# Mamba stage: six of sixteen products with C on GpSimd, the gate behind the third scan, rings of six and five buffers

## What was changed

States 3 and 7 join the states whose product with C is made by GpSimd. The gate of the step before moves from behind the first scan to behind the third. The dBu ring grows from four to six buffers, the ring of products from four to five, and both are now indexed over all steps. The softplus works in place: `ratio` is kept in `sqr[0]` and `lp` in `u`, so two buffers go, and `squares` waits for `lp` of the step before.

```diff
--- before.py
+++ after.py
@@ -57,10 +57,11 @@
 
     STEPS = LAYERS * NB
     UNIT = TOK + 1
-    RING = 4
+    RING = 6
+    ST = 5
     CHUNK = 4
     NCHUNK = NS // CHUNK
-    BY_POOL = (1, 5, 9, 13)
+    BY_POOL = (1, 3, 5, 7, 9, 13)
 
     wi = [sb(f"wi{k}", [P, 2 * HALF * P], F32) for k in range(2)]
     cwb = sb("cwb", [P, TAPS, HALF * P], F32)
@@ -84,16 +85,14 @@
     mx = [sb(f"mx{q}", [P, HALF, TOK], F32) for q in range(2)]
     u = [sb(f"u{q}", [P, HALF, TOK], F32) for q in range(2)]
     sqr = [sb(f"sqr{i}", [P, HALF, TOK], F32) for i in range(NQ)]
-    ratio = sb("ratio", [P, HALF, TOK], F32)
     shifts = sb("shifts", [P, NQ + 1], F32)
-    lp = sb("lp", [P, HALF, TOK], F32)
     dt = [sb(f"dt{q}", [P, HALF, TOK], F32) for q in range(2)]
     dtx = [sb(f"dtx{q}", [P, HALF, TOK], F32) for q in range(2)]
     bcf = [sb(f"bcf{q}", [2 * NS, TOK], F32) for q in range(2)]
     Bb = [sb(f"Bb{g}", [P, CHUNK, TOK], F32) for g in range(NCHUNK)]
     Cb = [sb(f"Cb{g}", [P, CHUNK, TOK], F32) for g in range(NCHUNK)]
     dbu = [sb(f"dbu{i}", [P, HALF * UNIT], F32) for i in range(RING)]
-    st = [sb(f"st{i}", [P, HALF * UNIT], F32) for i in range(RING)]
+    st = [sb(f"st{i}", [P, HALF * UNIT], F32) for i in range(ST)]
     yz = sb("yz", [P, HALF, TOK], F32)
 
 
@@ -239,7 +238,7 @@
             def y_mm(n, i):
                 pe.wait_ge(s["pmul" if i in BY_POOL else "cmul"], products(n, i, i in BY_POOL))
                 for h in range(HALF):
-                    mm = pe.matmul(PY[:, h, used(n):TOK], ident[:], STH[i % RING][:, h, used(n):TOK],
+                    mm = pe.matmul(PY[:, h, used(n):TOK], ident[:], STH[(n * NS + i) % ST][:, h, used(n):TOK],
                                    start=False, stop=(i == NS - 1))
                 mm.then_inc(s["y_mm"], 1)
 
@@ -352,7 +351,7 @@
 
             def decay_of_dt(n):
                 act.wait_ge(s["spread"], n * 4 + 4)
-                after(act, s["lp"], n - 1)
+                after(act, s["dt"], n - 1)
                 a(u[n % 2][:], ab[:], ACT.Exp, scale=-1.0).then_inc(s["u"], 1)
 
             def copy_z(n, h):
@@ -363,6 +362,7 @@
             def squares(n, which):
                 act.wait_ge(s["u"], n + 1)
                 after(act, s["ratio"], n * (NQ - 1))
+                after(act, s["lp"], n)
                 for i in which:
                     a(sqr[i][:], u[n % 2][:], ACT.Square, bias=shifts[:, i:i + 1]).then_inc(s["sqr"], 1)
 
@@ -445,13 +445,11 @@
 
             def log1p(n):
                 dve.wait_ge(s["lead"], n + 1)
-                after(dve, s["lp"], n)
-                left = sqr[0]
+                ratio = sqr[0]
                 for i in range(1, NQ):
                     after(dve, s["ratio"], n * (NQ - 1) + i - 1)
-                    v.scalar_tensor_tensor(ratio[:], sqr[i][:], LOG1P[i][1], left[:], ALU.add,
+                    v.scalar_tensor_tensor(ratio[:], sqr[i][:], LOG1P[i][1], ratio[:], ALU.add,
                                            ALU.mult).then_inc(s["ratio"], 1)
-                    left = ratio
 
             def scan(n, i):
                 dve.wait_ge(s["dA"], n * NS + (i + 1))
@@ -459,17 +457,17 @@
                 x = DA[i % 2][:, :UNIT + TOK]
                 h = x
                 if i in BY_POOL:
-                    after(dve, s["y_mm"], n * NS + i - RING + 1)
-                    h = st[i % RING][:, :UNIT + TOK]
-                v.tensor_tensor_scan(h, x, dbu[i % RING][:, :UNIT + TOK], 0.0, ALU.mult, ALU.add).then_inc(s["scan"], 1)
+                    after(dve, s["y_mm"], n * NS + i - ST + 1)
+                    h = st[(n * NS + i) % ST][:, :UNIT + TOK]
+                v.tensor_tensor_scan(h, x, dbu[(n * NS + i) % RING][:, :UNIT + TOK], 0.0, ALU.mult, ALU.add).then_inc(s["scan"], 1)
 
             def cmul(n, i):
                 if i % CHUNK == 0:
                     dve.wait_ge(cl[i // CHUNK], 16 * (n + 1))
-                after(dve, s["y_mm"], n * NS + i - RING + 1)
+                after(dve, s["y_mm"], n * NS + i - ST + 1)
                 dve.wait_ge(s["scan"], n * NS + (i + 1))
                 t = used(n)
-                v.tensor_tensor(STH[i % RING][:, :, t:TOK], DAH[i % 2][:, :, t:TOK],
+                v.tensor_tensor(STH[(n * NS + i) % ST][:, :, t:TOK], DAH[i % 2][:, :, t:TOK],
                                 bcast(Cb[i // CHUNK][:, i % CHUNK, t:], 1, HALF), ALU.mult).then_inc(s["cmul"], 1)
 
             def gate(n):
@@ -489,7 +487,7 @@
 
                 more, far = n + 1 < STEPS, n + 2 < STEPS
                 return {
-                    0: lambda: gate(n - 1) if n else None,
+                    2: lambda: gate(n - 1) if n else None,
                     6: lambda: normed(n + 2) if far else None,
                     7: lambda: residual(n - 1) if n else None,
                     9: lambda: log1p(n + 1) if more else None,
@@ -524,11 +522,11 @@
             def softplus(n, part):
                 if part == 0:
                     gp.wait_ge(s["ratio"], (n + 1) * (NQ - 1))
-                    gp.tensor_tensor(lp[:], u[n % 2][:], ratio[:], ALU.mult).then_inc(s["lp"], 1)
+                    gp.tensor_tensor(u[n % 2][:], u[n % 2][:], sqr[0][:], ALU.mult).then_inc(s["lp"], 1)
                 elif part == 1:
                     after(gp, s["dA"], (n - 1) * NS)
                     gp.wait_ge(s["lp"], n + 1)
-                    gp.tensor_tensor(dt[n % 2][:], lp[:], mx[n % 2][:], ALU.add).then_inc(s["dt"], 1)
+                    gp.tensor_tensor(dt[n % 2][:], u[n % 2][:], mx[n % 2][:], ALU.add).then_inc(s["dt"], 1)
                 else:
                     after(gp, s["dbu"], (n - 1) * NS)
                     gp.wait_ge(s["dt"], n + 1)
@@ -545,14 +543,14 @@
                 if i % CHUNK == 0:
                     gp.wait_ge(bl[i // CHUNK], 16 * (n + 1))
                 after(gp, s["scan"], n * NS + i - RING + 1)
-                gp.tensor_tensor(DBUH[i % RING][:, :, :TOK], dtx[n % 2][:], bcast(Bb[i // CHUNK][:, i % CHUNK, :], 1, HALF),
+                gp.tensor_tensor(DBUH[(n * NS + i) % RING][:, :, :TOK], dtx[n % 2][:], bcast(Bb[i // CHUNK][:, i % CHUNK, :], 1, HALF),
                                  ALU.mult).then_inc(s["dbu"], 1)
 
             def multiply(n, i):
                 gp.wait_ge(cl[i // CHUNK], 16 * (n + 1))
                 gp.wait_ge(s["scan"], n * NS + (i + 1))
                 t = used(n)
-                h = STH[i % RING][:, :, t:TOK]
+                h = STH[(n * NS + i) % ST][:, :, t:TOK]
                 gp.tensor_tensor(h, h, bcast(Cb[i // CHUNK][:, i % CHUNK, t:], 1, HALF), ALU.mult).then_inc(s["pmul"], 1)
 
             for i in range(RING):
```

## The program it belongs to

```python
xi, z = split(x @ ip_w.T)                       # 256 channels each
xi = silu(conv1d_causal(xi, taps=4) + cb)
dt, B, C = split(xi @ xp_w.T)
dt = softplus(dt @ dtp_w.T + dtp_b)
dA  = exp(dt[..., None] * A)                     # A = -exp(A_log), 16 states
dBu = dt[..., None] * B[:, :, None, :] * xi[..., None]
h_t = dA_t * h_(t-1) + dBu_t                     # for each channel and state
y_t = sum over the 16 states of h_t * C_t
y = (y + xi * D) * silu(z)
out = y @ op_w.T                                 # h = h + out
```

## Where the time went without the edit

| | |
|---|---|
| time, median of 3 (lowest to highest) | 5026.52 us (5025.15 to 5029.66) |
| profiled execution: its time, its span | 5029.44 us, 5027.6 us |
| PE, DVE, ACT, POOL busy over the span | 86%, 72%, 62%, 59% |
| DVE, POOL busy in 2000 to 2500 us (mamba) | 445.24, 426.40 of 500 us |
| ACT, PE busy in 2000 to 2500 us | 344.16, 380.48 of 500 us |
| granted TensorE clock in 2000 to 2500 us | 0.92 |

### Its profile

How to read it: one execution, slowest core, us unless ns; L and a number is a source line. 1 busy time by engine, 2 the same in 40 slices (tenths; PEclk the granted TensorE clock), 3 DMA queues, 4 the chain that set the end, 5 groups by cost and what they waited for, 6 DMA issues and landing times. The chain is left out here.

```text
span 5027.6 us, 63957 instructions
## 1 busy us (share of the span) xinstructions
PE 4313.5 (86%) x18792; PEld 2713.6 (54%) x18792; DVE 3628.7 (72%) x4593; ACT 3092.6 (62%) x7020; POOL 2979.4 (59%) x2190
## 2 busy tenths in 40 slices
PE   6777777877777777777776999999999899999998
PEld 3444444444444444455553666666666366666663
DVE  4988888888888988888886655555556355555563
ACT  5666666666666666666665556666655366666553
POOL 4888888888888888888885333444433034444330
PEclk7999999999999999999997999999999999999999
DMA  4333333333333333333331000000000000000000
GB/s 141 129 125 127 127 127 135 123 126 127 127 134 121 127 125 125 129 134 131 137 136 59 17 15 1 1 1 0 1 7 2 30 1 0 0 0 0 7 0 17
DMA packets 88463, 360.93 MB, mean 72 GB/s; under 512 B 11424, under 2 KB 18496, under 8 KB 88224
## 3 DMA queue, kind: packets, MB, share of 16 engines
q1 hardware_dynamic: 88224, 358.23, 20.0%
HBM read 353.47 MB, written 4.72 MB: 71 GB/s over the span
## 5 line engine op out<-in xcount | busy, mean ns | idle before, releaser
L242 PE MATMUL banks<-st,ident 128*128 128x320 f32 (+1 forms) x4096 | 1381.6, 473 | 526.3 <-POOL st L556 373.4
L548 POOL TENSOR_TENSOR dbu<-dtx,Bb 128x640 f32<-128x640 f32 x1024 | 1552.3, 1545 | 0.1
L242 PEld LDWEIGHTS banks<-st,ident 128*128 128x128 f32 x4096 | 818.8, 210 | 1037.9 <-POOL st L556 491.4
L384 ACT ACTIVATE banks<-dt,aneg 128x320 f32<-128x320 f32 x2048 | 990.9, 521 | 474.9 <-DVE st L472 445.7
L464 DVE TENSOR_TENSOR_SCAN banks<-banks,dbu 128x641 f32<-128x641 f32 x768 | 1145.1, 1491 | 135.5 <-ACT banks L384 122.3
L1252 POOL TENSOR_TENSOR pb_s<-pb_s,rc_s 128x512 f32<-128x512 f32 x512 | 521.4, 1039 | 793.1 <-DVE rc_s L1209 793.1
L1203 DVE TENSOR_REDUCE nmx_s<-banks 128x2 f32<-128x512 f32 x512 | 329.7, 686 | 536.6 <-PE banks L1031 536.6
L472 DVE TENSOR_TENSOR st<-banks,Cb 128x640 f32<-128x640 f32 (+1 forms) x768 | 606.8, 790 | 66.2 <-PE banks L242 0.5
L1146 ACT ACTIVATE pb_s<-banks,nmx_s 128x256 f32<-128x256 f32 x1024 | 470.9, 472 | 250.8 <-DVE nmx_s L1203 250.8
L556 POOL TENSOR_TENSOR st<-st,Cb 128x640 f32<-128x640 f32 (+1 forms) x256 | 403.2, 1575 | 338.3 <-DVE st L464 338.3
L936 POOL TENSOR_TENSOR pb_x<-pb_x,rc_x 128x1024 f32<-128x1024 f32 x96 | 182.5, 1901 | 373.6 <-DVE rc_x L883 373.6
(11 more groups left out here) (146 smaller groups left out, 6301.5 us busy)
## 6 DMA issues: line engine op xcount, KB each, us to landing
Bb<-scratch SPq DMA_DIRECT2D x256, 640.0 KB, 3.8
Cb<-scratch SPq DMA_DIRECT2D x256, 640.0 KB, 3.8
scratch<-bcf SPq DMA_DIRECT2D x64, 40.0 KB, 3.4
hT<-in_xT SPq DMA_DIRECT2D x1, 2048.0 KB, 9.0
cwb<-in_cw SPq DMA_DIRECT2D x8, 256.0 KB
out_xT<-hT SPq DMA_DIRECT2D x8, 256.0 KB, 2.1
wi<-in_wi SPq DMA_DIRECT2D x4, 256.0 KB
weights<-in_L_qT SPq DMA_DIRECT2D x1, 512.0 KB, 4.1
```

What stands on the lines that cost most here:

```text
L242: mm = pe.matmul(PY[:, h, used(n):TOK], ident[:], STH[i % RING][:, h, used(n):TOK], start=False, stop=(i == NS - 1))
L384: e = a(DAH[i % 2][:, h, :TOK], dt[n % 2][:, h, :], ACT.Exp, scale=aneg[layer(n) % 2][:, h, i:i + 1])
L548: gp.tensor_tensor(DBUH[i % RING][:, :, :TOK], dtx[n % 2][:], bcast(Bb[i // CHUNK][:, i % CHUNK, :], 1, HALF), ALU.mult).then_inc(s["dbu"], 1)
```

## Measured

New time over old: 1.0402, so slower.

The changed kernel takes 5228.0 us (median of four, 5225.1 to 5236.43) against 5027.05 us, a ratio of 1.0402 with a 95% interval of 1.0384 to 1.042: 201 us more, 3.1 us for each of the 64 steps on average. Counted from gate to gate in the two traces, the first 48 steps grew by 3.7 us each and the 16 of the last layer by 1.7 us.

A forecast was written before the change was run, and what follows sets the result against it. VectorE's order of scans and products bounds the 41.8 us step. Saving 1.6 plus 1.5 us, less 1 to 1.5 us after log1p, leaves about 2 us; 48 steps at 2.1 and 16 at 1.7 give 128 us: 4900 us (4845 to 4970).

The forecast's parts named there:

- puts the gate where TensorE should be done, another 1.5 us: Mamba step, VectorE's gate: moved later, it no longer waits for the last product of the step before, saving 1.5 us a step.
- The two products given to GpSimd, forecast at 1.6 us a step: Mamba step: two products of 0.82 us leave VectorE, saving 1.6 us a step; GpSimd's 23 operations become 25.
- The second place: After log1p: state 7's late product delays the second convolution matmul, silus and decay 10; the 0.56 us wait grows 1 to 1.5 us.
- GpSimd would not become the limit: GpSimd's 25 operations fill about 38 to 39 us a step; its 5.2 us wait for scans holds the 3.3 us more.
- softplus in place costs nothing: Softplus, written in place: it frees memory only.
- the rings just keep up: The enlarged rings of dBu and products should just keep up; no size given.
- The way to the slower side that I named: GpSimd's two products slow it and ScalarE's chain, late products hold the ring of states: +0.7 us a step, 5070 us; slower 0.06.

## Review

### Why the prediction was wrong

I forecast 4900 us (4845 to 4970), faster with a chance of 0.90. It is 5228 us, 4.0% slower.

**The main cause is the gate behind the third scan.** With the gate alone put back behind the first scan the changed kernel takes 5061 us, 167 of 201 us less; with the gate alone moved, the kernel before goes from 5028 to 5240 us (one execution). The gate multiplies the sum of the step before with silu(z). TensorE's product of `xi` with diag(D), which opens the new sum (the diag product), and the sums wait for it. Behind them in TensorE's list stands the z product, behind that ScalarE's copy of z, and behind the copy in ScalarE's list the decay of state 3. VectorE came to the scan of state 3 on average 5.6 us before its decay, once in every step.

**The step of the prediction that failed** is "puts the gate where TensorE should be done, another 1.5 us". It looked at what the gate waits for and not at what waits for the gate. The first half was right: the gate's wait on TensorE, 1.5 us a step, went away entirely. But in place of 1.5 us saved, the late gate alone cost 3.3 us a step (213 us over 64 steps), because the chain from the gate to the decay of state 3 is no shorter than before and less work covers it. In the kernel before, two products (states 0 and 2) and two scans (1 and 2), 4.5 us of work, lay between the gate and scan 3, and in one step of its trace the decay came just as they ended; in the changed kernel only one product of 0.8 us lies there.

**TensorE's clock made the new wait longer.** In a step of the changed kernel TensorE sat idle for 5.26 us until the gate was through, and the granted clock over the next 7 us was 0.64, a mix of the 1.2 and 2.4 GHz levels; in the kernel before it was idle for 0.92 us and the clock 1.00. From the start of the diag product to the end of the z product it took 5.7 us instead of 3.0 us, so in that step 2.7 of the 6.4 us of wait are the lower clock. That step is one of the longer ones: from 500 to 2400 us the same stretch took 4.8 us in the mean instead of 2.9 us, after 2.7 us without work instead of 0.9 us, so some 1.9 us of a mean wait of 5.6 us go with the slower matmuls. By these means the late gate would still cost about 2.2 us a step at the clock of before (an estimate: 5.6 less 1.9, less the 1.5 us saved at the gate). No run holds the clock up with the gate late, so its share of the 201 us is not measured; the late gate with the z products ahead of the diag product and the copies behind the decay of state 3 shows neighbouring steps with waits of 2.66 us at a clock of 1.00 and 5.56 us at 0.74. The Trainium skill, "TensorE: Matmul & The Clock Gate", Part 1, says that the array's clock is gated by how busy it has been of late, between two levels; this trace agrees.

**The path is longer than the one link.** With the z products put ahead of the diag product the kernel with the late gate takes 5093 us, not the 4940 us that I then expected, and moving the copies too changes nothing (5094 us). ScalarE's norm, ahead of the decay of state 5, waits for the mean square, which TensorE makes after three sums behind the gate: 239 us of waits from 100 to 2500 us in the latter run, 11 us in the kernel before.

**The two products given to GpSimd, forecast at 1.6 us a step, brought nothing either.** Done alone they make the kernel slower: 5064 us, ratio 1.0076 (1.0059 to 1.0092). Each saved product turned into a wait. In a step of the changed kernel with the gate put back, scan 4 waits 1.24 us for its decay instead of 0.30 us, since VectorE no longer has the product of state 3 ahead of it and ScalarE is no sooner. The second place was forecast: the second convolution matmul behind the late product of state 7 was to hold ScalarE's silus and the decay of state 10, so that the wait after log1p would grow by 1 to 1.5 us. The trace has this: TensorE's convolution stands behind the sum of state 7, which starts as GpSimd's product ends, and from the start of log1p to scan 10 it is 5.29 us instead of 4.30 us. Only the wait itself did not grow (0.45 us against 0.56 us), since log1p grew into it. With the gate's wait 0.3 us longer, 0.94 + 0.99 + 0.3 - 1.65 is 0.6 us a step, or 38 us over 64 steps, against 34 us measured with the gate put back. These are readings of one step, but the means agree: from 500 to 2000 us the idle time ahead of all scans grew by 0.8 us a step, log1p by 1.2 us and the gate's wait by 0.3 us, less 1.65 us for the products, 0.6 us again. The missed term is the first: I took every saved 0.82 us of VectorE for time, where ScalarE's decay ended the wait already.

**log1p grew from 3.7 to 5.0 us a step, which I had not forecast.** It is not the writing in place: that alone leaves the time at 5028 us (1.0004, 0.9994 to 1.0013) and the operations at a mean of 1.23 us. It comes with the six products alone, where the first of the three operations takes 2.24 us on average instead of 0.82 us, and in one step of its trace GpSimd no longer pauses there. The Trainium skill, "SBUF — State Buffer", section "SBUF: two separate sides", says that a VectorE operation with two SBUF inputs and a GpSimd operation that reads SBUF take turns at one pair of ports. The trace agrees: these operations and GpSimd's stretch where they meet (GpSimd's product from 1.53 to 2.12 us), while VectorE's product with C, which reads one input from PSUM, stays at 0.82 us. Most of this growth is hidden: with the gate put back, scan 10 still waits 0.45 us for its decay after log1p. This is read from the trace; no run with six products keeps log1p short.

**Right were** the reading that GpSimd would not become the limit (it still waits 233 us of 1900 us for scans, and 110 us with the gate put back) and that softplus in place costs nothing. That the rings just keep up is nearly so: with six products and the early gate VectorE waits about 0.5 us a step more for dBu, with rings of four as with six and five. The way to the slower side that I named, GpSimd's late products holding the ring of states at +0.7 us a step and 5070 us, has nearly the time that the six products take alone (5064 us). The nearness is luck in good part: a late product was a cause, but VectorE waited for no buffer of that ring in that run. Neither way gave 5228 us.

### What to carry to other kernels

Before an operation that waits is moved later, follow what waits for it, through the in-order list of each engine, until the chain comes back to the engine that you want to relieve; the time from the move to that point must still be covered by other work. Work taken from the busiest engine is worth only what the engine feeding it can follow: look at what ends its wait just behind the place where the work was. A moved wait on TensorE can cost twice: here more idle time stood ahead of the chain of matmuls that hung on it, and the chain then ran at a lower clock.

### What the runs showed of the hardware

- The same four matmuls took 1.34 us after 0.92 or 1.90 us without work and 2.50 us after 4.19 or 5.26 us; the granted clock of the windows behind was 1.00 in the former cases and 0.74 and 0.64 in the latter. The idle time just ahead does not settle it alone: about 2 us went with 1.9 us for these matmuls in steps of the changed kernel, and with 1.34 us where the z products stood ahead of them.
- VectorE's fp32 operation on two SBUF inputs of 128x640 took 0.80 us where GpSimd was idle at its start, 1.90 us in a step where a GpSimd product was under way, and 2.24 us on average over the run with six products alone; written in place or not made no difference.
